# A graph layer on one core: the projection placed beside the first sort, softmax limits from prepared masks, part of the weighing on ACT

## What was changed

Normalisation and projection become a helper whose work is issued within the first sort: ACT takes means and squares of the nodes before the sort's transposes, the DVE makes the scale once, then PE and ACT project 23 of the 49 blocks before the first phase and three or four behind each phase. The bias becomes a product with a row of ones, and ACT does the evictions; ACT's 49 counts are spread over the phases. In preparing, two running minima per tile of the cut rows are computed once and stored with the cuts; the eight copies of the cuts in memory become one, read with a broadcast. In the attention, two of the four scans per group become plain operations on these masks, the backward scan reads the forward one, the subtraction of the maximum becomes a second product, and in every other item ACT weighs one of the two tiles with eight operations, one per head. In the GAT stage ACT's copy of the next indices stands earlier in its group.

```diff
+    def chunk(self, j):
+
+        if j == 0:
+            return range(0, self.FIRST)
+        left = QB - self.FIRST
+        return range(self.FIRST + left * (j - 1) // LOGP, self.FIRST + left * j // LOGP)
+
...
+    def sync_stores(self, s):
+        for n in range(QB):
+            s.wait_ge(self.kept, n + 1)
+            s.dma_start(self.kv_rows[n * P:(n + 1) * P, :], self.rows[:, n % self.RING, :]).then_inc(self.saved[n % self.RING], 16)
+        for i in range(self.RING):
+            s.wait_ge(self.saved[i], 16 * ((QB + self.RING - 1 - i) // self.RING))
+
...
+    def vector_scales(self, v):
+
+        v.wait_ge(self.rooted, 1)
+        v.reciprocal(self.rstd[:], self.root[:]).then_inc(self.scaled, 1)
+        v.wait_ge(self.scaled, 1)
+        v.tensor_tensor(self.shift[:], self.less[:], self.rstd[:], ALU.mult).then_inc(self.scaled, 1)
+
+    def scalar_start(self, a):
+
+        a.wait_ge(self.w_loaded, 96)
+        for i in range(3):
+            at = slice(i * D, (i + 1) * D)
+            scale = HD ** -0.5 if i == 0 else 1.0
+            for k in range(2):
+                a.activation(self.W[:, k, at].rearrange("p (h d) -> p h d", h=HEADS), self.W_in[:, k, at].rearrange("p (d h) -> p h d", h=HEADS), ACT.Copy, scale=scale)
+            m = a.activation(self.brow[:, at].rearrange("p (h d) -> p h d", h=HEADS), self.b_in[:, at].rearrange("p (d h) -> p h d", h=HEADS), ACT.Copy, scale=scale)
+        m.then_inc(self.w_ready, 1)
+        a.wait_ge(self.x_loaded, 32)
+        a.wait_ge(self.filled, 2)
+        AHEAD = 2
+        for n in range(QB + AHEAD):
+            if n < QB:
+                if n >= 2:
+                    a.wait_ge(self.averaged, n - 1)
+                a.activation(self.spare[0][:, n % 2, :], self.x_sb[:, n, :], ACT.Copy, scale=-1.0 / D, accum_out=self.less[:, n:n + 1]).then_inc(self.averaged, 1)
+            b = n - AHEAD
+            if b >= 0:
+                a.wait_ge(self.averaged, b + 1)
+                if b >= 2:
+                    a.wait_ge(self.squared, b - 1)
+                a.activation(self.spare[1][:, b % 2, :], self.x_sb[:, b, :], ACT.Square, bias=self.less[:, b:b + 1], accum_out=self.spread[:, b:b + 1]).then_inc(self.squared, 1)
+        a.wait_ge(self.squared, QB)
+        a.activation(self.root[:], self.spread[:], ACT.Sqrt, scale=1.0 / D, bias=self.eps[:, 0:1]).then_inc(self.rooted, 1)
+        a.wait_ge(self.scaled, 2)
+        self.put_stage(a, 0)
+
+    def put_stage(self, a, n):
+        if n >= 2:
+            a.wait_ge(self.swung, n - 1)
+        a.activation(self.stage[:, n % 2, :], self.x_sb[:, n, :], ACT.Identity, scale=self.rstd[:, n:n + 1], bias=self.shift[:, n:n + 1]).then_inc(self.staged, 1)
+
+    def put_out(self, a, n):
+        a.wait_ge(self.multiplied, n + 1)
+        a.activation(self.q_sb[:, n, :], self.psq[:], ACT.Copy)
+        if n >= self.RING:
+            a.wait_ge(self.saved[n % self.RING], 16 * (n // self.RING))
+        a.activation(self.rows[:, n % self.RING, :], self.pskv[:], ACT.Copy).then_inc(self.kept, 1)
+
+    def scalar_chunk(self, a, j):
+        for n in self.chunk(j):
+            if n + 1 < QB:
+                self.put_stage(a, n + 1)
+            a.wait_ge(self.swung, n + 1)
+            if n >= 2:
+                a.wait_ge(self.multiplied, n - 1)
+            a.activation(self.xT[:, n % 2, :], self.psT[n % 2][:], ACT.Copy).then_inc(self.xT_ready, 1)
+            if n >= 1:
+                self.put_out(a, n - 1)
+
+    def turn(self, t, n):
+        t.wait_ge(self.staged, n + 1)
+        if n >= 2:
+            t.wait_ge(self.xT_ready, n - 1)
+        t.transpose(self.psT[n % 2][:, 0:P], self.stage[:, n % 2, 0:P], self.c["ident"][:])
+        t.transpose(self.psT[n % 2][:, P:D], self.stage[:, n % 2, P:D], self.c["ident"][:]).then_inc(self.swung, 1)
+
+    def tensor_start(self, t):
+        t.wait_ge(self.w_ready, 1)
+        t.wait_ge(self.filled, 2)
+        self.turn(t, 0)
+
+    def tensor_chunk(self, t, j):
+        for n in self.chunk(j):
+            if n + 1 < QB:
+                self.turn(t, n + 1)
+            t.wait_ge(self.xT_ready, n + 1)
+            if n >= 1:
+                t.wait_ge(self.kept, n)
+            for to, at in ((self.psq, slice(0, D)), (self.pskv, slice(D, 3 * D))):
+                for h in range(2):
+                    t.matmul(to[:], self.xT[:, n % 2, h * P:(h + 1) * P], self.W[:, h, at], start=h == 0, stop=False)
+                m = t.matmul(to[:], self.ones[:], self.brow[:, at], start=False, stop=True)
+            m.then_inc(self.multiplied, 1)
+
+
...
                 low_stages(low_bits)
+                if beside:
+                    beside.vector_scales(v)
                 for level in range(LOGP + 2, LOGP + GB + 2):
...
             @block.tensor
             def _(pe):
+                if beside:
+                    beside.tensor_start(pe)
+                    beside.tensor_chunk(pe, 0)
                 for j in range(1, LOGP + 1):
...
                             m.then_inc(turned, 1)
+                    if beside:
+                        beside.tensor_chunk(pe, j)
...
             @block.scalar
             def _(a):
+                if beside:
+                    beside.scalar_start(a)
+                    beside.scalar_chunk(a, 0)
                 a.wait_ge(packed, 8)
-                for b in range(BLOCKS):
-                    if b:
-                        a.wait_ge(counted, b)
-                    a.activation(junk[:], key_f[:], ACT.Sign, bias=edge[:, b:b + 1], accum_out=counts[:, b:b + 1]).then_inc(counted, 1)
                 bank = 0
...
                             a.activation(y[h][0][:, i * BANK:(i + 1) * BANK], ps[h][i][:], ACT.Copy).then_inc(evened, 1)
+                    if beside:
+                        beside.scalar_chunk(a, j)
+                    for b in range(BLOCKS * (j - 1) // LOGP, BLOCKS * j // LOGP):
+                        if b:
+                            a.wait_ge(counted, b)
+                        a.activation(junk[:], key_f[:], ACT.Sign, bias=edge[:, b:b + 1], accum_out=counts[:, b:b + 1]).then_inc(counted, 1)
+                if beside:
+                    beside.scalar_end(a)
 
 
...
                 s.wait_ge(cut_made, 5)
-                for h in range(HEADS):
-                    s.dma_start(cuts.rearrange("(c t h) e -> h t c e", t=T, h=HEADS)[h], cut[:]).then_inc(stored, 16)
                 s.dma_start(flags.rearrange("k (c t) -> t k c", t=T), flag[:], allow_slow_non_contiguous=True).then_inc(stored, 16)
-                s.wait_ge(stored, 16 * (9 + HEADS))
+                s.wait_ge(masked, 2 * C)
+                s.dma_start(cuts.rearrange("(c t) e -> t c e", t=T), mask[:]).then_inc(stored, 16)
+                s.wait_ge(stored, 16 * 10)
 
...
+                ch.wait()
+                for k in range(C):
+                    fore, rear = cut[:, k, 0:P], cut[:, k, 1:P + 1][:, ::-1]
+                    v.tensor_tensor_scan(mask[:, k, P + 1:2 * P + 1], fore, fore, 0.0, ALU.min, ALU.min).then_inc(masked, 1)
+                    v.tensor_tensor_scan(mask[:, k, 2 * P + 1:3 * P + 1][:, ::-1], rear, rear, 0.0, ALU.min, ALU.min).then_inc(masked, 1)
+                v.wait_ge(stored, 16 * 10)
 
...
                 def load_cut(h, m):
-                    q.dma_start(cut[h][:], cuts[bass.ds(m * P, P), 0:P + 1]).then_inc(cut_loaded[h], 16)
+                    q.dma_start(cut[h][:], cuts[bass.ds(m * TH, TH), 0:3 * P + 1].unsqueeze(1).to_broadcast([TH, HEADS, 3 * P + 1])).then_inc(cut_loaded[h], 16)
                     q.dma_start(flag[h][:], flags[:, bass.ds(m * TH, TH)].partition_broadcast(HEADS)).then_inc(cut_loaded[h], 16)
...
                     t.wait_ge(weighted, m + 1)
+                    if j % 2 and not isinstance(m, int) or j % 2 and m:
+                        t.wait_ge(lightened, s * (H // 2) + ((j - 1) // 2 - 5))
...
-                            t.transpose(ps_p, ahead, c["ident"][:]).then_inc(turned_p, 1)
+                            t.matmul(ps_p, c["ident"][:], s_tile[1 - h][:].rearrange("p t h -> p (t h)"), start=True, stop=False)
+                            t.matmul(ps_p, ahead, minus[:], start=False, stop=True).then_inc(turned_p, 1)
...
+                        if j % 2 == 0 and valid(m):
+                            if j == LAG - H + 1:
+                                a.wait_ge(tiled, s)
+                                a.wait_ge(multiplied, m + 1)
+                            lighten((h * H + j - LAG) % (2 * H))
...
+                def lighten(ring):
+
+                    for e in range(HEADS):
+                        of = kv[:, ring, 1, D + e * HD:D + (e + 1) * HD]
+                        i = a.activation(of, of, ACT.Copy, scale=kv[:, ring, 1, 2 * D + e:2 * D + e + 1])
+                    i.then_inc(lightened, 1)
...
-                    v.tensor_tensor_scan(ahead, cut[1 - h][:, 0:P], ps_s[:, 0:P], LOWEST, ALU.add, ALU.max)
```

(85 more changed lines are left out.)

26 lines of the change are left out of this document (15 added, 11 removed).

## What the kernel has to compute

```python
def gnn(h, rows, cols):                      # h = layernorm(x)
    q = (h @ Wq + bq).reshape(n, HD, HEADS) * HD ** -0.5     # HEADS = 8, HD = 32
    k = (h @ Wk + bk).reshape(n, HD, HEADS)
    v = (h @ Wv + bv).reshape(n, HD, HEADS)
    s = einsum('edh,edh->eh', q[rows], k[cols])
    m = segment_max(s, rows)
    e = exp(s - m[rows])
    z = segment_sum(e, rows)
    return segment_sum((e / z[rows])[:, None, :] * v[cols], rows).reshape(n, -1) @ Wo + bo
x = x + gnn(layernorm(x), src, dst)
x = x + gat_gated_experts(layernorm(x), edge_index)
```

## Baseline

| | |
|---|---|
| median of 3 runs | 5389.83 us (5388.3 to 5394.89) |
| profiled execution | 5409.02 us, span 5407.2 us |
| PE / PEld busy | 3736.3 / 2719.1 us (69% / 50%) |
| DVE busy | 4087.0 us (76%) |
| ACT / POOL busy | 1569.5 / 2807.0 us (29% / 52%) |
| granted TensorE clock, mean | 0.837 |

### Profiler output for the unedited kernel

One profiled execution on the slowest core, in us unless ns is written; L12 is line 12 of the kernel. 1 busy time (PEld: TensorE's weight loads), 2 busy tenths in 40 slices (PEclk: granted clock), 3 DMA queues, 4 the chain that ended last, 5 costly groups with the idle time before them and its releaser, 6 DMA issues. The chain is left out here.

```text
span 5407.2 us, 88711 instructions
## 1 busy us (share of the span) xinstructions
PE 3736.3 (69%) x18649; PEld 2719.1 (50%) x18650; DVE 4087.0 (76%) x9776; ACT 1569.5 (29%) x4346; POOL 2807.0 (52%) x2825
## 2 busy tenths in 40 slices
PE   0111289999999999999999851116788888888840
PEld 0110156666666666666666541106666666676630
DVE  7996349999999999999999858843555555555567
ACT  7110222322333233333332215023333333333310
POOL 0001007777777777777777600003777777777730
PEclk9755599999999999999999975556888888888865
DMA  1001526666666666666666832023121221212127
GB/s 63 0 0 59 92 103 199 194 195 195 195 195 194 193 197 194 193 194 195 195 195 195 172 94 69 5 39 79 41 60 45 54 52 48 52 48 52 48 58 245
DMA packets 354172, 634.59 MB, mean 117 GB/s; under 512 B 105862, under 2 KB 222295, under 8 KB 349495
## 3 DMA queue, kind: packets, MB, share of 16 engines
q0 software_dynamic: 168896, 448.94, 30.9%
q1 hardware_dynamic: 178192, 178.57, 11.0%
q10 hardware_dynamic: 7020, 6.40, 0.3%
HBM read 565.12 MB, written 68.55 MB: 117 GB/s over the span
## 5 line engine op out<-in xcount | busy, mean ns | idle before, releaser
L947 POOL DMA_INDIRECT edge_kv<-kv_rows,edge_slot x1664 | 1645.8, 989 | 670.6 <-issue 405.9
L1612 POOL DMA_INDIRECT gat_edge_rows<-gat_table,gat_edge_slot x1088 | 1118.7, 1028 | 368.0 <-issue 322.3
L994 PE MATMUL edge_ps_acc<-edge_kv,edge_hot 128*128 128x264 f32 x3328 | 905.5, 395 | 131.1 <-DVE edge_kv L1161 130.5
L985 PE MATMUL edge_ps_q<-att_q_sb,edge_hot_t 128*128 x3332 | 949.0, 407 | 14.1 <-DVE edge_kv L1092 7.3
L994 PEld LDWEIGHTS edge_ps_acc<-edge_kv,edge_hot 128*128 128x128 f32 x3328 | 609.0, 191 | 265.5 <-issue 157.5
L1044 ACT ACTIVATE edge_hot_t<-edge_ps_h 128x256 f32<-128x256 f32 x834 | 320.3, 384 | 1281.7 <-PE edge_ps_h L977 1248.4
L985 PEld LDWEIGHTS edge_ps_q<-att_q_sb,edge_hot_t 128*128 128x128 f32 x3332 | 568.3, 190 | 153.5 <-issue 34.6
L1092 DVE TENSOR_TENSOR edge_kv<-edge_kv,edge_ps_q 128x512 f32<-128x512 f32 x832 | 564.8, 679 | 22.6 <-DMA edge_kv<-kv_rows,edge_slot 16.8
L1161 DVE TENSOR_TENSOR edge_kv<-edge_kv 128x512 f32<-128x512 f32 x832 | 568.2, 683 | 0.5 <-ACT edge_kv L1070 0.5
L1631 PE MATMUL gat_edge_ps<-gat_xT_all,gat_edge_W 128*128 (+1 forms) x3136 | 536.1, 337 | 45.0 <-DMA gat_edge_B<-in 42.2
L1098 DVE TENSOR_REDUCE edge_s_tile<-edge_kv 128x16 f32<-128x512 f32 x832 | 563.4, 677 | 0.0
(11 more groups left out here) (440 smaller groups left out, 4951.7 us busy)
## 6 DMA issues: line engine op xcount, KB each, us to landing
gat_edge_lo_wide<-gat_lo_line SPq DMA_DIRECT2D x34, 1024.0 KB
edge_kv<-kv_rows,edge_slot POOLq DMA_INDIRECT x1664, 3.6
expert_out<-gat_edge_y_sb SPq DMA_DIRECT2D x49, 512.0 KB
gat_y_in<-expert_out SPq DMA_DIRECT2D x49, 512.0 KB
gat_edge_rows<-gat_table,gat_edge_slot POOLq DMA_INDIRECT x1088
kv_rows<-proj_rows SPq DMA_DIRECT2D x49, 256.0 KB
att_cuts<-att_prepare_cut SPq DMA_DIRECT2D x8, 858.0 KB
edge_cut<-att_cuts SPq DMA_DIRECT2D x104, 64.5 KB
```

The costliest lines, as they stand in the source:

```text
L947: e.indirect_dma_start(out=kv[:, k, x, 0:2 * D], out_offset=None, in_=kv_rows, in_offset=bass.IndirectOffsetOnAxis(ap=slot[h][:, i * STEP ...
L985: i = t.matmul(ps_q[j % 2][:, x * D:(x + 1) * D], hot_t[j % 2][:, x * P:(x + 1) * P], q_sb[:, b, :], start=True, stop=True)
L994: i = t.matmul(ps_acc[(j - LAG - 1) % 2][:, 0:A], hot[(j + 1) % 2][:, x * P:(x + 1) * P], kv[:, ring, x, D:2 * D + HEADS], start=x == 0, s ...
L1612: e.indirect_dma_start(out=rows[h][:, j, :], out_offset=None, in_=records, in_offset=bass.IndirectOffsetOnAxis(ap=slot[h][:, j:j + 1], axi ...
```

## Timing with the edit

The edit cost 0.77% of the run time.

The changed kernel takes 5433.26 us (5420.49 to 5444.15) where the kernel before took 5390.19: ratio 1.0077 (95%: 1.0064 to 1.0091), some 43 us slower.

What follows compares the result with a forecast made beforehand. In the attention the DVE never waits in its large operations; eased, 21.0 us a group was expected, near POOL's 20.2 and PE's 20.5. Gains of 55 us (sort and preparing), 110 (attention) and 5 (GAT) gave 5,220 us, 8 in 10 between 5,100 and 5,340.

Steps and rivals of the forecast that it cites:

- the price of a projection block: Projection inside the sort: one block, with bias product and two ACT evictions that cannot overlap the products, estimated at 5.2 us.
- the 23 blocks ahead of the first phase: Start of the sort: block 23 done near 246 us while the sort asks for PE at 193.5 us, 50 us late.
- the later phases and at the end: Sort: ACT's blocks (19 us) and counts (15 us) exceed its 21 us: 14 us late, six times, about 18 at the end.
- The removed stage: Before the attention: stand-alone normalisation and projection, about 192 us with the barrier, taken away.
- the single store of the cuts: Preparing: one store of a third of the bytes replaces eight; 13 us saved net of 26 new scans.
- The attention's gain: Edge attention: groups of eight items fall from 22.1 to 21.0 us, 110 us over 104 groups.
- The forecast price of a group: Edge attention: 21.0 us expected per group, with POOL needing about 20.2 us for sixteen gathers and PE some 20.5 us.
- ACT's share of the weighing: Edge attention: halving four of eight DVE weighings, together with replacing two scans, frees about 1.6 us per group.
- The earlier index copy in the GAT stage: GAT stage: copying the next indices earlier may give 5 us.
- The rival: Sort at TensorE's lower clock: block 9 us, sort grows 320, ACT's small operations eat attention's gain: about 5,460 us; slower 0.12.
- the placement: Projection inside the sort: the 192 us stage goes, the sort grows some 150 us; forecast to gain 42 us.

## Afterwards

### Why the prediction was wrong

The forecast was 5,220 us, faster with a chance of 0.84; the kernel takes 5433 us and is slower by 0.77%.

**The main cause: one-row bias products hold TensorE at its lower clock.** The step that failed is the price of a projection block, forecast at 5.2 us. It takes 9.4 us in the mean of the 23 blocks ahead of the sort's first phase (9.96 in half of them), because PE is granted 0.50 to 0.61 of its clock (0.50 is the lower of its two levels) in the stretches read between 136 and 341 us, although it is busy for 92 to 96% of them. With the bias products made from 128 rows instead of one, and nothing else changed, the granted clock is 1.00 between 136 and 246 us, a block takes 5.16 us and the kernel 5264.3 us: 169 us less, 2.3% faster than before instead of 0.8% slower. The Trainium skill, "TensorE: Matmul & The Clock Gate", in the section "Why this matters for your kernels", gives a single product of 32 contraction rows the same time as one of 128. At equal clock the trace comes near that for one row too: where the changed kernel had the full clock for a moment, the one-row product for k and v took 1.12 us, and the one of 128 rows took 1.02 (timeline of PE, the changed kernel):

```profile
132.55 1.12 PE L341 MATMUL att_sort_pskv<-att_sort_brow,att_sort_ones_row 1*128 1x512 f32 x2
```

What the rows change is the clock, and with it the neighbours: the q product takes 2.05 us in most blocks beside one-row products and 1.10 us beside those of 128 rows.

**What the block's price did to the sort.** The forecast had the 23 blocks ahead of the first phase done near 246 us, 50 us late, and with 128 rows they are done at 245.7 us. In the changed kernel the first transposes come at 341.2 us, 148 us late. In each later phase ACT, which has to evict the blocks and count besides, waits for PE block after block (timeline of ACT in the changed kernel, idle before in brackets):

```profile
519.24 0.38 ACT L300 ACTIVATE att_q_sb<-att_sort_psq 128x256 f32<-128x256 f32 x1 [8.33 <-PE att_sort_pskv L341]
...
529.20 0.38 ACT L300 ACTIVATE att_q_sb<-att_sort_psq 128x256 f32<-128x256 f32 x1 [8.33 <-PE att_sort_pskv L341]
...
529.95 2.00 ACT L580 ACTIVATE att_sort_junk<-att_sort_key_f,att_sort_edge 128x2048 f32<-128x2048 f32 x1
...
544.71 0.36 ACT L568 ACTIVATE att_sort_t<-att_sort_ps 128x256 f32<-128x256 f32 x1
```

Only after the last block (529.95) do seven counts run, 15 us, and then the phase's own eviction (544.71), for which the sort has been waiting. To the start of the next stage that makes 272 us, forecast at 150: 148 ahead of the first phase, 98 in the phases behind it, 26 at the end. With 128 rows it is 105 us (the next stage starts at 579.5 us, before the change at 474.6): 52 ahead of the first phase, as forecast, and 53 in the later phases and at the end, where 102 were forecast. So at the full clock the forecast was too high there. The removed stage of 192 us and the single store of the cuts (10.5 us measured, 13 forecast) were right.

Beyond the sort there is one small loss that the forecast lacked: from the first gather to the first addition of the attention pass 52.7 us instead of 38.7. PE's first work there now waits for a matrix of minus ones that the DVE makes behind an 11 us memset. And the first gather is recorded with 12.0 us instead of 0.95; it ends when that memset has ended (timeline of POOL, before, then after):

```profile
794.86 0.95 POOL L947 DMA_INDIRECT edge_kv<-kv_rows,edge_slot  x1 [2.19 <-DMA edge_slot<-att_idx_rows]
```
```profile
864.67 12.03 POOL L1008 DMA_INDIRECT edge_kv<-kv_rows,edge_slot  x1 [2.42 <-DMA edge_slot<-att_idx_rows]
```

The second gather starts at 877.0 us, 12.3 us behind the first; before, it started 1.3 us behind, during the same memset. The DVE's first product with gathered rows waits for rows last (4.58 us), so the late gathers count at least as much as PE's wait. What holds the first gather up isn't shown.

**The attention's gain was forecast at 110 us and isn't there.** With everything changed but the place of the projection, the kernel takes the time of before (ratio 1.0000, 0.9990 to 1.0011). The forecast price of a group, 21.0 us, was right as the least that the remaining work allows, and was taken as the mean. POOL needs 1.25 us from one gather to the next (0.95, and 0.30 until the next), 20.0 us for the sixteen of a group. At 21 us that leaves little room to make good a delay. When rows come late the DVE waits, PE has a gap, and its clock falls (changed kernel; first the timeline, then stretches: window and its length, busy time and instructions of PE, PEld, DVE, ACT and POOL, granted clock, DMA share, GB/s):

```profile
1496.64 0.69 DVE L1167 TENSOR_TENSOR edge_kv<-edge_kv,edge_ps_q 128x512 f32<-128x512 f32 x1 [2.17 <-DMA edge_kv<-kv_rows,edge_slot]
...
1498.40 0.22 PE L1093 MATMUL edge_ps_x<-edge_spot,att_pick 128*8 128x32 f32 x2 [1.23 <-DVE edge_spot L1184]
...
1501.43 2.10 PE L1057 MATMUL edge_ps_acc<-edge_kv,edge_hot 128*128 128x264 f32 x4 [0.60 <-DVE edge_kv L1236]
```
```profile
1494.00:1499.00 5.00, 3.39 (x18) 2.21 (x16) 2.76 (x8) 1.94 (x9) 3.93 (x4) 1.00 0.82 245
1499.00:1502.00 3.00, 2.36 (x10) 1.68 (x11) 2.65 (x11) 2.36 (x11) 2.08 (x4) 0.87 0.74 216
1502.00:1505.00 3.00, 3.00 (x9) 1.77 (x8) 2.90 (x9) 1.15 (x5) 1.47 (x2) 0.50 0.68 205
1505.00:1508.00 3.00, 3.00 (x11) 2.21 (x10) 0.84 (x2) 0.22 (x2) 1.21 (x2) 0.50 0.52 129
```

The product that takes 1.05 us elsewhere takes 2.10 us here, and in the last stretch the DVE has 0.84 us of work in three. In the changed kernel, between 1000 and 2900 us, 34 of 86 groups take under 21.2 us and 14 over 22.5 (up to 25.7); the mean is 21.83 us, against a regular 22.19 before. With one gather of sixteen left out, the projection behind the sort in both, the mean group fell from 22.04 to 21.52 us and the kernel gained 74 us, which bears out the part of the gathers, though 9 of 87 groups stayed over 22.5 us. That the clock's fall is what makes the late groups long is read from traces such as this one; no run held the clock up with the gathers late. Nor is POOL alone the limit: in the millisecond from 1500 us it still waits 70.1 us for PE to free a buffer, and the DVE waits 16.4 us for ACT besides the 33.5 us for rows. Late gathers may slow PE and a slow PE may hold up gathers; which comes first in a long group isn't shown.

**ACT's share of the weighing is a loss.** Shortening the DVE's work by it was half of the idea, and without it (the projection behind the sort in both) the kernel is 0.53% faster, about 29 us: groups then take 21.74 us in the mean instead of 22.04, only 5 of 86 over 22.5 us instead of 20 of 85, the DVE waits 4.9 us instead of 36.9 us per millisecond for rows, and the clock stays at 0.99 instead of 0.96. The masks, the single store of the cuts and the other small parts are worth as much, which is why all of these together come to nothing. The earlier index copy in the GAT stage, forecast at 5 us, alone gave 0.9997 (0.9987 to 1.0006): nothing.

**The rival was named and priced too low.** The prediction gave bursts at the lower clock, with a block of 9 us and 5,460 us in all, as the way to a slower kernel, and gave slower a chance of 0.12. Its reasons came true: the block was 9.4 us, and ACT's small operations cost more than they freed. That its time came within 27 us is partly luck: it had the sort grow by 320 us, where 272 were measured, and its own terms (205 us saved, 320 lost, no gain in the attention) add up to some 5,505 us. The page of before showed a granted clock of 0.5 in slices 3 to 5, in the sort and behind it, which spoke for the rival, though PE was busy there for only one or two tenths of the time.

**The sum.** Three errors lead from the forecast to the measured time. The lower clock cost 169 us. The other parts, forecast at 128 us (attention 110, cuts 13, GAT 5), gave nothing. And the placement, forecast to gain 42 us, gains 127 at the full clock (5390.9 us with the projection behind the sort, 5264.3 with it inside and 128 rows), 85 better than forecast: 5220 + 169 + 128 - 85 = 5432. Some 47 of these 85 us are the sort, which grew by 105 us at the full clock and not by 152; the rest lies in stages behind it and stays open. In ratios: without the placement nothing (1.0000), with it 1.0077; by the run with 128 rows the one-row products cost 0.0309 of that (1.0077 - 0.9768), and without them the placement would have been worth a gain of 2.3%.

### What to carry to other kernels

Before folding a bias into a matmul as a product with one row of ones, look at the granted clock of the stretch where it stands: here that product doubled the time of its neighbours, and filling the 128 rows was worth 3.1%. When work is put beside a stage, price it at both clocks and on the engine that has to serve the stage next. And when the slowest engine of a loop is eased, ask how much room the next one, here POOL with 20.0 us of gathers in 21, has to catch up after a delay; with little of it, part of the gain came here as short groups among long ones.

### What the runs showed of the hardware

- A PE that is busy about 95% of the time, with one-row fp32 products of 256 and 512 columns between products of 128 rows, was granted 0.50 to 0.61 of its clock in the stretches read over 200 us; with 128 rows in those products it was granted 1.00. What in a one-row product makes the difference these runs don't show.
- A wait of 1.23 us and two shorter ones (0.42 and 0.60 us) on PE in the attention were followed by some 6 us at 0.50 of the clock, after which it rose again (1.00 from 1508 to 1514 us).
- In all six kernels that make the matrix of minus ones, the first gather of the attention, issued within 0.4 us of an 11.06 us memset on the DVE, is recorded with 11.9 to 12.3 us. In the two kernels that don't (the one before, and that one with the index copy alone moved) the same memset runs and the first gather takes 0.95 us. The six differ from the two in the loading of the cuts as well, so which difference holds the gather up isn't shown.
